# Moving the weights' low halves and layer 0's sums from GpSimd to VectorE in an eight-core interaction network

### What is the reference?

```python
# x: 39 embeddings of 32 numbers per batch row, gathered from 39 tables
hidden = x
for i in range(3):                       # W0: (39*39, 200); W1, W2: (39*100, 200)
    z = einsum('bmd,bnd->bmnd', x, hidden).reshape(B, -1, 32)
    cur = relu(einsum('bcd,co->bod', z, W[i]) + b[i][None, :, None])
    if i != 2:
        hidden, direct = cur[:, :100], cur[:, 100:]
    else:
        direct = hidden = cur
    finals.append(direct)
p = concatenate(finals, axis=1).sum(-1)  # (B, 400)
h = relu(concatenate([p, dense_ctx], 1) @ W_top1 + b_top1)
y = relu(h @ W_top2 + b_top2) @ W_top3
```

### What was edited?

POOL keeps only the gathers (the last one now waits until the first pass is mixed). Layer 0's sums are one reduction each on DVE, placed four units after the pass ends. The low halves of all pieces are made by DVE, behind the z_lo of the same unit in which ACT makes the high half.

```diff
-DVE_LO_BEHIND = {6: 0, 8: 1, 10: 2}
-POOL_LO_BEHIND = {2: 4, 7: 3}
+LO_BEHIND = {3: 4, 6: 0, 8: 1, 10: 2, 11: 3}
...
-            for p in range(LAST):
-                if GATHERED_FIRST + p < CHUNKS:
-                    gather(GATHERED_FIRST + p)
-                if p >= 1 and p <= CHUNKS:
-                    sum_direct(p - 1)
-                if p in POOL_LO_BEHIND:
-                    split_lo(W0_PIECES + POOL_LO_BEHIND[p])
-                if p + 1 in LATE_PASS:
-                    split_lo(LATE_PASS[p + 1])
+            for c in range(GATHERED_FIRST, CHUNKS):
+
+                pool.wait_ge(units_mixed, END_UNIT[c - GATHERED_FIRST])
+                gather(c)
...
+            def sum_direct(p):
+
+                dve.wait_ge(passes_activated, p + 1)
+                c = PASSES[p][1]
+                dve.tensor_reduce(mixed[0:HIDDEN, 0, CHUNK_BATCH * c:CHUNK_BATCH * (c + 1)],
+                                  activated[p % ACTIVATED_SLOTS][0:HIDDEN, 1].rearrange("p (b d) -> p b d", d=DIM),
+                                  axis=AXIS.X, op=ALU.add).then_inc(layer0_summed, 1)
...
-                if k in DVE_LO_BEHIND:
-                    split_lo(W0_PIECES + DVE_LO_BEHIND[k])
+                if k >= TURNED_AFTER + 1 and ends_pass(k - TURNED_AFTER - 1) and UNITS[k - TURNED_AFTER - 1][0] < CHUNKS:
+                    sum_direct(UNITS[k - TURNED_AFTER - 1][0])
+                if k in LO_BEHIND:
+                    split_lo(W0_PIECES + LO_BEHIND[k])
+                if k in LATE_AT:
+                    split_lo(LATE_AT[k])
```

More of the change, by code:

```diff
@@ L119 @@
 DIRECT = [{1: 0}, {1: 1}, {0: 2, 1: 3}]
-SUM_STEPS = DIM.bit_length() - 1
 SUMS_AT_ONCE = 4
@@ L242, in tower @@
         passes_activated, results_read = sem("passes_activated"), sem("results_read")
-        halves_added, layer0_summed = sem("halves_added"), sem("layer0_summed")
+        layer0_summed = sem("layer0_summed")
         last_relu, last_relu_dve, last_summed = sem("last_relu"), sem("last_relu_dve"), sem("last_summed")
```

### What does the profiler show before the change?

One profiled execution on the slowest core, in us unless ns is written; L12 is line 12 of the kernel. 1 busy time (PEld: TensorE's weight loads), 2 busy tenths in 40 slices (PEclk: granted clock), 3 DMA queues, 4 the chain that ended last, 5 costly groups with the idle time before them and its releaser, 6 DMA issues.

```text
span 420.0 us, 6039 instructions; the slowest of 8 cores (409.7 to 420.0 us)
## 1 busy us (share of the span) xinstructions
PE 364.1 (87%) x2406; PEld 357.5 (85%) x2406; DVE 348.9 (83%) x218; ACT 218.6 (52%) x510; POOL 108.2 (26%) x76
## 2 busy tenths in 40 slices
PE   0086696796999999979999999999999999999991
PEld 0076686696999899879999999999999999999980
DVE  1262778799799999998999999999999999999610
ACT  2132355463366565544566557376666767566520
POOL 5886379299100209110209000000000000000000
PEclk9986996987899999969999999999999999999996
DMA  4768889985728380789384554799564572810000
GB/s 108 187 146 211 224 239 242 235 234 152 195 52 220 93 221 26 185 238 224 92 217 127 162 178 103 175 211 220 160 162 135 126 212 51 229 31 0 2 2 0
DMA packets 23941, 63.27 MB, mean 151 GB/s; under 512 B 7143, under 2 KB 12811, under 8 KB 23809
## 3 DMA queue, kind: packets, MB, share of 16 engines
q1 hardware_dynamic: 20995, 59.90, 54.5%
q10 hardware_dynamic: 2150, 2.67, 2.2%
q0 software_dynamic: 768, 0.32, 0.9%
HBM read 60.70 MB, written 2.17 MB: 150 GB/s over the span
## 4 chain that ended last, share of the span: by engine, by line
PE 49%; DVE 22%; DMA 10%; POOL 9%; issue 5%; SPq 1%; ACT 1%; ACTq 0%; DVEq 0%
PE mix L674 47%; DVE z L598 12%; DVE z_lo L604 9%; DMA factors<-x_rows 6%; POOL gathered L417 5%; POOL activated L436 3%; DMA gathered<-table,table_rows 2%; DMA x_rows<-gathered 2%; PE mix L692 1%; PE mix L722 1%; POOL mixed L439 1%; POOL w_split L445 1%; DMA all_ids<-ids 1%; DVE copied L610 1%; SPq L292 0%
## 5 line engine op out<-in xcount | busy, mean ns | idle before, releaser
L674 PE MATMUL mix<-w_split,z_hi 126*128 126x400 f32 (+4 forms) x1166 | 231.0, 349 | 24.9 <-ACT z_hi L478 21.1
L674 PEld LDWEIGHTS mix<-w_split,z_hi 126*128 126x128 f32 (+2 forms) x1166 | 207.7, 196 | 25.3 <-issue 21.1
L598 DVE TENSOR_TENSOR z<-factors,other 126x1792 f32<-126x1792 f32 (+5 forms) x91 | 168.9, 1856 | 37.9 <-DMA factors<-x_rows 24.7
L478 ACT ACTIVATE z_hi<-z 126x1792 fp32r<-126x1792 f32 (+5 forms) x91 | 136.8, 1503 | 120.3 <-DVE z L598 120.3
L604 DVE TENSOR_TENSOR z_lo<-z,z_hi 126x1792 fp32r<-126x1792 f32 (+5 forms) x91 | 170.5, 1875 | 0.0
L674 PEld LDWEIGHTS mix<-w_split,z_lo 126*128 126x128 f32 (+2 forms) x1104 | 141.4, 199 | 22.1 <-DVE z_lo L604 21.9
L674 PE MATMUL mix<-w_split,z_lo 126*128 126x200 f32 (+2 forms) x1104 | 143.6, 281 | 18.2 <-DVE z_lo L604 18.2
L445 POOL TENSOR_TENSOR w_split<-late_raw,w_split 126x1400 fp32r<-126x1400 f32 (+2 forms) x5 | 32.3, 6462 | 92.3 <-ACT w_split L471 92.3
L523 ACT ACTIVATE mix<-mix,bias 100x32 f32<-100x32 f32 x176 | 45.1, 258 | 0.1
L486 ACT ACTIVATE copied<-mix 128x400 f32<-128x400 f32 x24 | 12.1, 506 | 53.6 <-PE mix L674 41.0
L436 POOL TENSOR_TENSOR activated<-activated 100x128 f32<-100x128 f32 (+3 forms) x32 | 33.7, 1052 | 20.5 <-ACT activated L490 18.6
(11 more groups left out here) (20 smaller groups left out, 24.0 us busy)
## 6 DMA issues: line engine op xcount, KB each, us to landing
factors<-x_rows SPq DMA_DIRECT2D x16, 882.0 KB
factors<-x_rows SPq DMA_DIRECT2D x16, 756.0 KB
factors<-x_rows SPq DMA_DIRECT2D x16, 640.0 KB, 12.5
factors<-x_rows SPq DMA_DIRECT2D x6, 819.0 KB
other<-hidden_rows SPq DMA_DIRECT2D x16, 252.0 KB
other<-hidden_rows SPq DMA_DIRECT2D x16, 128.0 KB, 10.2
hidden_rows<-activated ACTq DMA_DIRECT2D x16, 100.0 KB
raw<-w SPq DMA_DIRECT2D x2, 689.1 KB
```

Of the source, the lines that this page charges most:

```text
L478: act.activation(z_hi[k % Z_SLOTS][area(k)], z[k % Z_SLOTS][area(k)], ACT.Copy).then_inc(hi_made, 1)
L598: dve.tensor_tensor(z[k % Z_SLOTS][rows, tiles], factors[slot][rows, i:i + tiles.stop], other[slot][rows, j, :].unsqueeze(1).to_broadcast( ...
L674: mm = pe.matmul(place[:, b, 0:(splits.stop - splits.start) * MIX], part[k % Z_SLOTS][rows, i, P * b:P * (b + 1)], w[layer][rows, first + ...
```

### How fast was the old version?

| | of the slowest core |
|---|---|
| time of the profiled execution | 421.82 us |
| span in the profile | 420.0 us (cores: 409.7 to 420.0) |
| PE busy | 364.1 us (87%) |
| DVE busy | 348.9 us (83%) |
| ACT busy | 218.6 us (52%) |
| POOL busy | 108.2 us (26%) |
| POOL's halving steps in layer 0, 40 in all | 33.7 + 8.0 us |
| POOL's low halves of late pieces, 5 | 32.3 us |
| PE's wait for a low half made by POOL, in pass 8 | 3.84 us, once |
| turning a pass's sums on PE | 0.44 us on the chain of waits |

### What was predicted before the run?

From pass 8 on, PE and DVE were taken as nearly level, with DVE limiting the late-split passes. From 421.7 us, 8 us for those passes and 4 us for pass 8 come off: about 410 us, range 403 to 416.5.

### Faster or slower?

The edit saved 3.0% of the run time.

The kernel after takes 407.37 us (median of four runs, 405.98 to 408.69) where the kernel before took 420.26 us beside it: a ratio of 0.970, 95% interval 0.966 to 0.975. The profiled execution took 407.8 us; its slowest core has a span of 405.0 us, and the cores lie between 398.7 and 405.0 us (before: 409.7 to 420.0).

A forecast was written before the change was run, and what follows sets the result against it.

The forecast's parts named there:

- A late low half on POOL costs DVE about 3 us: Passes 10 to 14: POOL's split stretches DVE's z_lo, costing about 3 us; made on DVE it averages about 1.4 us.
- Five passes shrink by 8 us together: Passes 10 to 14: 104 us together become 96 at 19.2 us each, limited by DVE; about 8 us gained.
- Pass 8 gains 4 us: Pass 8: PE's 3.84 us wait goes, about 1.5 us returns as DVE work, POOL's stretch goes too; 4 us gained.
- Layer 0's sums on DVE cost nothing: Layer 0: eight short reductions, about half a microsecond each, cost nothing; DVE idles 2 to 3 us in most passes.
- The way to not faster: Late-split passes: stretched DVE instructions come from loads and stay, splits add 7 us; about 425 us; no own chance.

### Why was the prediction right?

Forecast were 410 us, range 403 to 416.5, and faster by over 2% as likeliest; measured were 407.37 us, 0.970 of the time before. The cause is that POOL's large subtractions hold DVE up while PE waits for what DVE makes, and that in pass 8 PE also waited for a low half that POOL made late. The number that shows it: ten POOL subtractions that nobody waits for, added to the kernel after, brought it from 407.4 to 419.8 us, all of the gain. Before, PE lost time in two ways: in waits and, right behind some of them, at a lower granted clock; the forecast had no term for the clock.

- *A late low half on POOL costs DVE about 3 us although POOL makes it; on DVE it costs 1.4 us.* Right in the main. Before, a z_lo beside such a split took 5.04 us in place of 2.01; over the five late splits the extra is 2.0 to 3.0 us, 2.6 on average. After, no z_lo is longer than 2.02 us, and the five splits take DVE 1.18 to 1.60 us each. With only these five given back to POOL the kernel took 414.1 us. The Trainium skill says in "SBUF — State Buffer", section "Who interferes with whom", that a DVE instruction with two SBUF inputs contends with a GpSimd instruction that reads SBUF, and that the order of issue decides which of the two is blocked. This case's traces agree on the contention, with 5.04 us for 2.01, where POOL began 0.18 us before the z_lo.
- *Five passes shrink by 8 us together, to just above PE's pace of 18.6 us, because DVE no longer stands still.* The mechanism was right, the size in part luck. From the turning of pass 8 to that of pass 15 the mean of the cores fell from 139.1 to 131.7 us, 7.4 us; the first pass with a late split went from 20.8 to 19.2 us. But the traced core, on which the forecast was counted, had lost time to the clock as well: behind a wait of 2.4 us for a held-up z_lo its granted clock was 0.50 (the lower of its two levels, 1.2 GHz of 2.4) for more than 5 us, in a pass of 22.9 us in which DVE was busy for only 20.8. On the three cores whose clock stayed at 1.00 in these passes the gain is 5.6 to 6.7 us; on the four that lost most to the clock, the traced one among them, it is 8.3 to 8.6. The five passes lay 19.9 to 22.9 us apart, not 20.3 to 22.9; their sum of 104 us is as stated.
- *Pass 8 gains 4 us: PE's wait for a low half in POOL's queue goes, and some DVE work comes back.* The mechanism was right, the term too small: the stretch from the turning of pass 7 to that of pass 8 fell by 6.1 us, from 26.4 to 20.25 (means of eight cores). PE's idle time in it fell by 4.4 us, about what was forecast, though from one core's 3.84 us; before, PE had waited 1.6 to 9.2 us for the piece, and after, one wait of 1.1 us for a z_lo is left on the core profiled. The missing 1.75 us is PE's busy time for the same work: the granted clock averaged 0.83 to 0.92 there on seven of the eight cores before, and 1.00 on all after. Behind the wait of 3.84 us, on the core traced, it was 0.50, and twelve matmuls took 4.37 us there, 2.37 after. With the piece only moved ahead in POOL's queue, the kernel before took 416.0 us, and the stretch 24.9 us: the queue was not all of it, since the split then held up a z_lo that PE needed (4.49 us for 1.75).
- *Layer 0's sums on DVE cost nothing.* Right. Each takes 0.41 us (forecast half a microsecond), and with only the sums back on POOL the kernel took 407.3 us, the same as without. Where their steps run on POOL they lengthen the z_lo beside them by about a quarter of a microsecond at most in layer 0, in which DVE waits for loads anyway.
- *The way to not faster: the long instructions come from the loads and stay.* Out. Both kernels read 60.70 MB, and the long instructions went with POOL's work and came back with it (5.04 us again with the five late splits back on POOL).

The terms were 8 + 4 = 12 us, measured 7.4 + 6.1 us, less 0.8 us by which pass 7 was turned later. That 0.8 us lies in layer 0, where kernels that differ little spread from 84.2 to 88.4 us; it isn't explained, and no run was made for it. Of the 2.6 us by which 410 missed 407.4, 1.4 lie in the starting point: the forecast started from 421.7 us, and the kernel before, with a fourth run, has a median of 420.3.

### What carries over to other kernels?

Work given to POOL is not free for DVE when both read two operands from the same memory: compare the length of DVE's instructions beside POOL's with the same shapes alone before counting an offload as a gain. Here 1.60 us of work on DVE cost it about 3 us when POOL did it. The halving sums in small steps were harmless here, but most of them ran in layer 0, where DVE waits for loads; small steps beside a DVE that is busy throughout were not tried. A piece of weights that an engine waits for should not stand behind a queue of slow work. And a wait of PE can cost more than its length: behind waits of 2.4 and 3.84 us its granted clock was at 0.50, though not on every core (on two the clock stayed at 1.00 behind a wait of 2.4 us). That is read from the traces; no run held the clock fixed.

### What was not expected of the hardware?

POOL loses too, and more. A POOL subtraction of 104x768 beside a fully busy DVE took from 3.0 to 15.1 us, and a late split of 1200 elements 3.07 or 11.41 us in the kernel before. The ten unused subtractions in the kernel that has them (shortest, median, longest in ns):

```profile
L437 POOL TENSOR_TENSOR gathered<-gathered x10: 3028/3130/15066, 130.6 to 230.9; 104x768 f32<-104x768 f32 x10
```

In that kernel POOL's first subtraction began at 130.56 us, and the first DVE instruction that got longer is the z at 144.60 us, right behind the addition at 144.11 us, which reads one operand from PSUM; in between DVE ran eight instructions of usual length with two SBUF operands each. In all three of the pairs that took 18 us together it is the instruction behind that addition. The Trainium skill states in "SBUF — State Buffer", section "Who interferes with whom", that a DVE instruction with at most one SBUF input, outside what it calls the 2-port perf modes, does not contend with GpSimd, which fits this. By the order of issue stated there, the eight instructions that began after POOL's should have waited; here they did not, and the trace decides. What decides when POOL gets in between two DVE instructions without such a gap, as at 136.2 us in the kernel before, is open. Whether a POOL instruction that only writes would have left DVE alone wasn't tried.
